# A recurrent memory in compact 32x32 blocks with a chunk of lead, and a selective scan that prepares each batch during the steps of another

**Trace summary.** The page is one execution under the profiler, slowest core; times in us unless marked ns, Lnnn a source line. Parts: engine busy times, 40 slices in busy tenths (PEclk is TensorE's granted clock), DMA queues, the critical chain, the costliest instruction groups (busy, mean ns, idle before and its releaser), DMA issues. The chain is left out here.

```text
span 9409.6 us, 109969 instructions
## 1 busy us (share of the span) xinstructions
PE 6565.9 (70%) x36292; PEld 3470.7 (37%) x36480; DVE 4731.6 (50%) x7361; ACT 3170.9 (34%) x6905; POOL 2124.2 (23%) x2294
## 2 busy tenths in 40 slices
PE   5677665668766787644556999967677666667677
PEld 3666651511244122211112444434244333334343
DVE  4545534356533665677773444444444555444444
ACT  2111023225433354233331122345354333345354
POOL 1222230322133220233341100033142000043241
PEclk7888776768887788877777687889898777788898
DMA  1000010122111110000000322111110000011110
GB/s 39 0 0 0 10 56 2 66 63 63 54 47 63 43 40 14 12 0 0 0 3 12 67 47 46 23 49 37 33 38 20 7 0 0 12 41 33 36 39 26
DMA packets 260733, 267.76 MB, mean 28 GB/s; under 512 B 113312, under 2 KB 190240, under 8 KB 258400
## 3 DMA queue, kind: packets, MB, share of 16 engines
q1 hardware_dynamic: 250080, 241.23, 9.9%
q0 software_dynamic: 10240, 21.25, 0.7%
HBM read 123.56 MB, written 71.66 MB: 21 GB/s over the span
## 5 line engine op out<-in xcount | busy, mean ns | idle before, releaser
L2036 PE MATMUL ps<-s_l2b_hc,ident 128*128 128x512 f32 x512 | 354.3, 830 | 403.2 <-DVE s_l2b_hc L2128 402.7
L2003 POOL TENSOR_TENSOR s_l2b_Bx<-s_l2b_du,s_l2b_B 128x512 f32<-128x512 f32 x256 | 409.8, 1624 | 620.5 <-DVE s_l2b_du L2116 375.1
L1869 DVE TENSOR_REDUCE s_l3l_negmax<-ps 128x4 f32<-128x512 f32 x256 | 175.0, 683 | 743.6 <-PE ps L1710 743.6
L1710 PE MATMUL ps<-s_l3l_qk 64*64 64x64 f32 (+1 forms) x5632 | 297.6, 255 | 289.6 <-DMA s_l3l_qk<-s_l3l_rope 270.6
L2123 DVE TENSOR_TENSOR_SCAN s_l2b_state<-s_l2b_decay,s_l2b_Bx 128x512 f32<-128x512 f32 x256 | 430.7, 1721 | 109.2 <-POOL s_l2b_Bx L2003 109.2
L1800 ACT ACTIVATE s_l3l_probs<-ps,s_l3l_biases,s_l3l_q_inverse 128x128 f32<-128x128 f32 x1024 | 455.6, 463 | 54.1 <-DVE s_l3l_biases L1871 53.6
L1648 POOL TENSOR_TENSOR s_l3l_probs<-s_l3l_probs,s_l3l_inverse 128x512 f32<-128x512 f32 x256 | 266.7, 1042 | 832.7 <-DVE s_l3l_inverse L1850 832.7
L1672 PE MATMUL ps<-s_l3l_hs,s_l3l_wqk 128*128 128x512 f32 x512 | 301.2, 694 | 195.7 <-DVE s_l3l_prod L1824 100.4
L1026 DVE TENSOR_REDUCE s_L3a_negmax<-ps 128x1 f32<-128x128 f32 (+3 forms) x512 | 236.0, 488 | 350.0 <-PE ps L862 347.7
L602 DVE TENSOR_REDUCE s_L1a_negmax<-ps 128x1 f32<-128x512 f32 x512 | 316.3, 681 | 145.2 <-PE ps L464 144.5
L877 PE MATMUL ps<-s_L3a_ks,s_L3a_qs 40*128 40x256 f32 (+3 forms) x1024 | 354.4, 597 | 31.4 <-DVE s_L3a_kvsq L1041 16.5
(11 more groups left out here) (673 smaller groups left out, 16026.0 us busy)
## 6 DMA issues: line engine op xcount, KB each, us to landing
s_l3l_qk<-s_l3l_rope SPq DMA_DIRECT2D x1024, 64.0 KB, 2.0
scratch_rope<-s_L3a_rope SPq DMA_DIRECT2D x32, 512.0 KB, 2.8
s_L3a_qs<-scratch_rope SPq DMA_DIRECT2D x64, 128.0 KB
s_L3a_ks<-scratch_rope SPq DMA_DIRECT2D x64, 128.0 KB
s_L0e_slots<-scratch_sent SPq DMA_DIRECT2D x16, 396.0 KB, 6.8
s_L1e_slots<-scratch_sent SPq DMA_DIRECT2D x16, 396.0 KB, 6.2
scratch_square<-s_L1a_rows SPq DMA_DIRECT2D x24, 256.0 KB, 3.1
scratch_parts<-s_L1a_split SPq DMA_DIRECT2D x16, 384.0 KB, 3.1
```

The lines of the kernel that those rows point to most:

```text
L1710: mm = pe.matmul(out[rows, P * k + at:P * k + at + size], t["qk"][rows, b % 2, c, 64 * m:64 * m + 64], t["qk"][rows, b % 2, 4 + c, key:key ...
L2003: pool.tensor_tensor(t["Bx"][:, n % 2, k, :], t["du"][:, k, :], t["B"][:, n % 2, :], ALU.mult).then_inc(s["bx_ready"], 1)
L2036: pe.matmul(ps[:, 4 + k, :], g["ident"][:, :], t["hc"][:, (n - 1) % 2, k, :], start=(n == 1), stop=(n == STATES)).then_inc(s["summed"], 1)
```

**Old kernel.**

| what | value |
|---|---|
| median of 3 executions | 9413.75 us (9409.73 to 9447.94) |
| profiled execution: its own time / its span | 9411.23 us / 9409.6 us |
| granted TensorE clock over the span | 0.808 |
| memory: first load issued, first VectorE operation of the loop, last addition | 54.83, 139.13, 1165.51 us |
| memory 142 to 1150 us: busy PE / DVE / POOL, granted clock | 714.94 (5106 records) / 525.85 / 252.04 us, 0.81 |
| scan: first load issued, first projection, last addition | 3873.05, 3886.00, 4933.43 us |
| scan 3860 to 4950 us: busy PE / DVE / ACT / POOL, granted clock | 545.32 / 800.84 / 345.26 / 413.92 us, 0.74 |

**Reference program.**

```python
# memory (L0_attn_a): 4 heads of 32, chunks of 64 tokens in the reference
rk = xh / max(norm(xh), 1e-12);  wk = rk shifted by one token;  v = x @ Ww.T
A0 = -where(strict, (wk @ wk.T) * L, 0);  A = inv(eye - A0)
intra = where(strict, (rk @ wk.T) * L, 0)
def step(S, ...):                 # over the chunks, in order
    v_new = A @ v - (A @ wk) @ S
    o = rk_g @ S + intra @ v_new
    S = gamma_C * S + wk_g.T @ v_new
out + (alpha * o) @ Wr.T

# selective scan (L2_attn_b): 256 inner channels, 16 states
xc = silu(causal_conv(x_in));  dt = softplus(dt_raw * w_dt + b_dt)
h = exp(dt * A) * h + dt * B * xc          # token after token
y = (sum over states of h * C + xc * D) * silu(z);  y @ W_out + residual
```

**Modification.** Memory: a head's 32x32 block is a tile of its own, at the head's 32 partitions, so all eight batches fit a 128x256 tile and a product is 32 matmuls of 32x32. The inverse of a chunk of 64 tokens takes nine steps for its two halves, written for the chunk ahead, between the pieces of the current chunk's state. Transposes move to VectorE, output copies to ScalarE, the residual's addition to GpSimd; norms are taken for four batches at once. The PE program is unrolled. Scan: the loop over batches is unrolled and the buffers of a batch are doubled; the next batch's preparation is put between the states of the current one; the convolution becomes four matmuls with diagonal weights; GpSimd and ScalarE wait for `scanned` instead of `hc_ready`. In the cut below, `steps_of` (not shown) holds the former VectorE work of preparation in pieces of two or three operations at states 6 to 13, `finish` two operations for each half instead of three.

```diff
--- before.py
+++ after.py
@@ memory @@
+CHUNK = 2 * SUB
+CHUNKS = T // CHUNK
+STEPS = 9
...
+            def products(out, lhsT, rhs, opens=False, closes=False):
+                for b in range(BATCH):
+                    for r in TILES_OF:
+                        mm = pe.matmul(out(r, b), lhsT(r, b), rhs(r, b), start=not closes and (b == 0 or not opens), stop=not opens and (b == BATCH - 1 or not closes))
+                return mm
...
+            def inverse(k, a, i):
+                pe.wait_ge(s[f"taken{a}"], count(k, STEPS, i))
+                if i == 0:
+                    pe.wait_ge(s["next_keys"], count(k, 1, 1))
+                    mm = products(lambda r, b: ps[r, a, 64 * b:64 * b + SUB + 1], lambda r, b: t["Kn"][r, b, SUB * a:SUB * a + SUB], lambda r, b: t["Kn"][r, b, SUB * a:SUB * a + SUB + 1])
+                elif i % 2:
+                    mm = products(lambda r, b: ps[r, 2 + a, cols(b)], lambda r, b: t["NT"][r, a, b, :], lambda r, b: t["TT"][r, a, 0, b, :])
+                elif i < STEPS - 1:
+                    mm = products(lambda r, b: ps[r, 2 + a, cols(b)], lambda r, b: t["TT"][r, a, 1, b, :], lambda r, b: t["P1"][r, a, b, :])
+                else:
+                    mm = products(lambda r, b: ps[r, 2 + a, cols(b)], lambda r, b: t["P1"][r, a, b, :], lambda r, b: t["TT"][r, a, 1, b, :])
+                mm.then_inc(s[f"products{a}"], 1)
...
+            def state(c, i):
+                if i == 0:
+                    pe.wait_ge(s["state_ready"], START + c * 3)
+                    pe.wait_ge(s["keys_ready"], START + c * 5 + 2)
+                    products(vr, half("K", 0), of("S")).then_inc(s["vr_ready"], 1)
+                elif i == 1:
+                    new_values(c, 0)
+                elif i == 2:
+                    update(c, 0)
+                elif i == 3:
+                    output(0)
+                    products(vr, half("K", 1), of("S"), opens=True)
+                    pe.wait_ge(s["state_ready"], START + c * 3 + 1)
+                    products(vr, of("KG"), of("gU"), closes=True).then_inc(s["vr_ready"], 1)
+                elif i == 4:
+                    new_values(c, 1)
+                elif i == 5:
+                    update(c, 1)
+                elif i == 6:
+                    output(1)
...
+            for i in range(STEPS):
+                inverse((0, 0), 0, i)
+                inverse((0, 0), 1, i)
+            for c in range(CHUNKS):
+                for i in range(STEPS):
+                    if c + 1 < CHUNKS:
+                        inverse((c, 1), 0, i)
+                        inverse((c, 1), 1, i)
...
+            def inverse(own, k, a, i):
+                T1, Tt, P1 = t["TT"][:, a, 0, :, :], t["TT"][:, a, 1, :, :], t["P1"][:, a, :, :]
+                done = (s[f"taken{a}"], count(k, STEPS, i + 1) - START)
+                vec.wait_ge(s[f"products{a}"], count(k, STEPS, i + 1))
+                gram = lambda at: ps[:, a, :].rearrange("p (b m) -> p b m", b=BATCH)[:, :, at:at + SUB]
+                if i == 0:
+                    for out, n in ((T1, 0), (Tt, 1), (t["NT"][:, a, :, :], 2)):
+                        own(vec.tensor_tensor(out, gram(0), spread(t["masks"][:, n, :]), ALU.mult))
+                    own(vec.tensor_tensor(T1, T1, spread(table(EYE)), ALU.add))
+                    own(vec.tensor_tensor(Tt, Tt, spread(table(EYE)), ALU.add), *done)
+                elif i % 2:
+                    own(vec.tensor_tensor(P1, lower(2 + a), spread(table(LEV2 + i // 2)), ALU.mult), *done)
+                    if i == STEPS - 2:
+                        own(vec.tensor_tensor(t["I"][:, a, :, :], gram(1), spread(t["masks"][:, 2, :]), ALU.mult))
+                elif i < STEPS - 1:
+                    own(vec.tensor_tensor(T1, T1, lower(2 + a), ALU.subtract))
+                    own(vec.transpose(flat(Tt), flat(T1)), *done)
+                else:
+                    own(vec.tensor_tensor(t["F"][:, a, :, :], Tt, lower(2 + a), ALU.subtract), *done)
...
+            with vec.Fori(0, CHUNKS - 1) as c:
+                own = Chain(vec, s["vec"], c, INVERSE_OWN + STATE_OWN, before)
+                for i in range(STEPS):
+                    for a in range(2):
+                        inverse(own, (c, 1), a, i)
+                    state(own, c, i)
...
@@ selective_scan @@
+    def side_work(b, n):
+        items = []
+        if n == 2 and b:
+            items.append(("out", b - 1))
+        if b + 1 == BATCH:
+            return items
+        return items + prepared(b + 1, n)
+    def prepared(b, n):
+        return {0: [("in", b, 0), ("in", b, 1)], 1: [("in", b, 2), ("in", b, 3)], 3: [("conv", b, 0), ("conv", b, 1)], 4: [("rows", b)], 5: [("u", b)]}.get(n, [])
...
+            for G in range(STEPS):
+                b, n = divmod(G, STATES)
+                if n == 0:
+                    pool.wait_ge(s["du_ready"], START + b * 2 + 2)
+                pool.wait_ge(s["b_taken"], START + G + 1)
+                for k in range(2):
+                    if G >= 2:
+                        pool.wait_ge(s["scanned"], START + 2 * (G - 2) + k + 1)
+                    pool.tensor_tensor(t["Bx"][:, n % 2, k, :], t["du"][:, b % 2, k, :], t["B"][:, n % 2, :], ALU.mult).then_inc(s["bx_ready"], 1)
...
+                elif what == "conv":
...
+                    for tap in range(4):
+                        mm = pe.matmul(out, t["taps"][:, item[2], tap, :], t["padded"][:, item[2], tap:tap + T], start=(tap == 0), stop=(tap == 3))
...
+            for G in range(STEPS):
+                b, n = divmod(G, STATES)
+                for k in range(2):
+                    vec.wait_ge(s["bx_ready"], START + 2 * G + k + 1)
+                    vec.wait_ge(s["decay_ready"], START + 2 * G + k + 1)
+                    if G:
+                        vec.wait_ge(s["hc_ready"], START + 2 * (G - 1) + k + 1)
+                    vec.tensor_tensor_scan(t["state"][:, k, :], t["decay"][:, n % 2, k, :], t["Bx"][:, n % 2, k, :], 0.0, ALU.mult, ALU.add).then_inc(s["scanned"], 1)
+                if n == 0 and b:
+                    finish(b - 1)
+                for k in range(2):
+                    vec.wait_ge(s["scanned"], START + 2 * G + k + 1)
+                    vec.wait_ge(s["bc_ready"], START + 2 * G + 2)
+                    if G >= 2:
+                        vec.wait_ge(s["summed"], START + 2 * (G - 2) + k + 1)
+                    vec.tensor_tensor(t["hc"][:, n % 2, k, :], t["state"][:, k, :], ps[:, 2 + n % 2, :], ALU.mult).then_inc(s["hc_ready"], 1)
+                if n == 2 and b:
+                    add_out(b - 1)
+                if b + 1 < BATCH:
+                    if n == 13:
+                        for k in range(2):
+                            taken(vec, ("conv", b + 1, k))
+                    steps_of(b + 1, n)
```

More of the change, by code:

```diff
@@ L1138, in _ @@
         @block.gpsimd
         def _(pool):
[L1140 to L1144, removed]
+            pool.memset(t["rk"][:, :, 0:1], 0.0).then_inc(s["cleared"], 1)
+            pool.memset(t["rk"][:, :, T + 1:T + 1 + CHUNK], 0.0).then_inc(s["cleared"], 1)
+            pool.memset(t["S"][:, :, :], 0.0).then_inc(s["cleared"], 1)
@@ new lines, in _, with keys_of_next, keys_of_state @@
+            pool.wait_ge(s["cleared"], START + 3)
+            def keys_of_next(k):
+                for a in range(2):
+                    pool.wait_ge(s[f"products{a}"], count(k, STEPS, 1 - STEPS))
+                c, ahead = k
+                pool.tensor_copy(t["Kn"][:, :, :], t["rk"][:, :, bass.ds(c * CHUNK + ahead * CHUNK, CHUNK + 1)]).then_inc(s["next_keys"], 1)
+            def keys_of_state(k):
+                c, ahead = k
+                at = lambda shift, n: bass.ds(c * CHUNK + (ahead * CHUNK + shift), n)
+                pos = lambda n: table(POS).rearrange("p (o m) -> p o m", o=1).broadcast_to([P, n, SUB])
+                pool.wait_ge(s["vr_ready"], count(k, 2, 0))
+                pool.tensor_copy(t["K"][:, :, :], t["rk"][:, :, at(0, CHUNK)]).then_inc(s["keys_ready"], 1)
+                pool.tensor_tensor(t["KG"][:, :, :], t["rk"][:, :, at(SUB, SUB)], pos(BATCH), ALU.mult).then_inc(s["keys_ready"], 1)
+                pool.wait_ge(s["u_ready"], count(k, 2, 0))
+                for sub in range(2):
+                    pool.tensor_tensor(t["RG"][:, :, SUB * sub:SUB * sub + SUB], t["rk"][:, :, at(SUB * sub + 1, SUB)], pos(BATCH), ALU.mult).then_inc(s["keys_ready"], 1)
+                tail = col(GTAIL).rearrange("p (o m) -> p o m", o=1).broadcast_to([P, BATCH, CHUNK])
+                pool.tensor_tensor(t["KT"][:, :, :], t["kt"][:, :, at(0, CHUNK)], tail, ALU.mult).then_inc(s["keys_ready"], 1)
@@ L1145, in _, with residual @@
+            def residual(b):
+                pool.tensor_tensor(x[:, batch_cols(b)], x[:, batch_cols(b)], h[:, batch_cols(b)], ALU.add).then_inc(s["added_h"], 1)
             pool.wait_ge(s["rk_ready"], START + BATCH)
-            pool.wait_ge(s["v_taken"], START + BATCH)
```

(244 more changed lines are left out.)

405 lines of the change are left out of this document (118 added, 287 removed).

**After the run.** The edit saved 8.4% of the run time.

The changed kernel takes 8637.9 us, median of four executions (8629.56 to 8644.0). A fourth execution of the kernel before moves its median to 9421.1 us; the ratio of after to before is estimated at 0.9164, with a 95% interval of 0.9142 to 0.9186. The profiled execution's own time is 8637.36 us, its span 8635.3 us, at a granted clock of 0.804.

The account below looks back on a forecast made before the run. Both stages were taken as chains with no engine full; afterwards TensorE was to bound the memory chunks and VectorE to run the scan without pauses. Savings of 545 and 210 us gave 9414 - 755, near 8660 us, between 8450 and 8900.

Parts of the forecast that it names:

- The memory stage: Memory stage: 32x32 tiles and the inverse off the state's chain end it near 620 us instead of 1166, about 545 less.
- start, first load to first inverse: Memory stage, before the first inverse: shrinks from 84 to about 73 us.
- first inverse: Memory stage, the inverse ahead of the first pass: adds about 40 us.
- seven passes: Memory loop: seven chunks of 29 products of 32 small matmuls, TensorE-bound, 65 us each with allowance, 455 us.
- last state: Memory stage, the state after the seven chunks: 30 us.
- end: Memory stage, what follows the last state: 10 us.
- 30 ns a record in another stage: Pitch seen in local attention, applied to the memory loop: 1.9 us a product of 64 records, 56 us a chunk.
- milder rival: Memory loop: TensorE held back by fetching its unrolled program, near 100 us a chunk and 8900 us; no separate chance given.
- eight 3.35 us reciprocals becoming two: Memory stage's start: the reason given for its shrinking from 84 to about 73 us.
- The scan: Selective scan: a batch falls from 131.4 to 100 us, about 210 us less over eight batches, first preparation exposed.
- without those pauses: Scan: VectorE no longer idles 44 us between batches; 16 states of about 4.9 us plus some 20 us a batch.
- The slower case: Memory loop: 928 small matmuls at 0.28 us make a chunk 260 us, time near 10250 us; slower given 0.03.

**Why the total came near the forecast, and most of its terms did not.**

**The main cause.** The memory stage brings 630 of the 774 us. With the scan put back alone the kernel took 8779.9 us: against 9421.1 us before, memory gives about 641 us, and against 8637.9 us the scan gives 142. A pass of 64 tokens in the memory loop fell from 126.3 to 53.7 us, and in it TensorE's busy time from about 90 to 28 us and VectorE's from 66 to 18 us (from 714.94 and 525.85 of 1008 us before, 187.28 and 120.79 of 355 us after). That fits the compact blocks, which leave out the zeros of the 128x128 blocks; no run put the large blocks back alone, so what the blocks give and what the moved copies and transposes give is not parted. What sets the pace of a pass now is the loading of TensorE's program, one packet of 16.4 KB every 3.66 us.

**The memory stage, forecast 545 us less, measured 630: the pass was mis-sized, and its limit wrongly named.** The forecast also added up its own terms wrongly. Counted from the stage's first load at 54.8 us they end at 663 us and not at the 620 that it wrote, so they give 503 us less, and 8700 us in all.

| term, us | forecast | measured |
|---|---|---|
| start, first load to first inverse | 73 | 44.1 |
| first inverse | 40 | 31.7 |
| seven passes | 455 | 376.2 |
| last state | 30 | 16.4 |
| end | 10 | 13.5 |

The pass is the largest miss. The forecast put a small product at 1.9 us, from 30 ns a record in another stage, and a pass at 56 us, or 65 with an allowance. It came out at 53.7 us, but not in that way: a record takes 13.4 ns inside a burst, 0.86 us for a product's 64; the rest is pauses of 1.8 us after every 128 records. A pass has 29 products of 32 matmuls, each matmul two records on TensorE; its 1856 records are 14.5 such blocks, and at one packet of 16.4 KB every 3.66 us that is 53 us. That bursts and pauses together come to 28.9 ns a record, close to the 30 taken from the other stage, is luck. The forecast's milder rival, program loading, was the mechanism, at half its forecast price (100 us a pass). Half the instructions for the same columns brought a pass of 28.2 us and 8435 us in all. Half the columns in as many instructions left it at 54.3 us. In the changed kernel a packet landed in 95 of 97 pauses. The Trainium skill, "Runtime: NRT & Kernel Launch", section "Instruction fetch mechanics", says that instructions come in 16 KiB blocks of 256, and the 16.4 KB packets agree; the Trainium skill also calls the crossing of a block "mostly hidden", and there this trace differs: 164 of 355 us were pauses, and the measurement decides.

**The start.** The norm takes 4.0 us a batch, from one key multiplication to the next, where it took 7.2, and the first inverse follows the last key multiplication by 2.2 us where it took 12.4. The forecast had only the eight 3.35 us reciprocals becoming two, and took 11 us for it, though the six that go are 20 us by themselves.

**The interleaving of inverse and state saves nothing as it stands.** With the inverse issued whole ahead of the state the kernel took 8642.0 us and a pass 54.1 us. The forecast counted moving the inverse off the state's chain among the causes; while loading sets the pace, that chain is hidden either way.

**The scan, forecast 210 us less, measured 142: the state was mis-sized.** The preparation did move under the states, and a batch fell from 131.4 to 109.2 us, not 100. The forecast let VectorE run "without those pauses", at 4.9 us a state. Its scans and multiplications take (389.9 + 160.6) / 128 = 4.3 us a state, and it waits 154.7 / 128 = 1.2 us more, 5.5 in all. Why B (the factor that GpSimd multiplies with) and the decay come late was shown only in part. Letting ScalarE take the next batch's side products one state later left 156.0 us of waiting and took 8664.9 us; TensorE then waited 38.0 us for ScalarE, so this does not clear the order of the side work. Splitting the convolution's 7.03 us on TensorE over two states, with the two products behind it a state later, took 19.3 us of the waiting away and 23 us off the stage, with 8625.1 us in all, a difference the whole time cannot be told by. What makes up the remaining 135 us is open. A second cost was not tried: the scans run beside GpSimd's multiplications, and where a pair of scans takes 2.33 us undisturbed the mean pair took 389.9 / 128 = 3.0 us; what that costs the stage no run shows.

**The sum**, 8660 us forecast and 8637.9 measured, is close by luck: the memory stage gave 85 us more than the forecast wrote (127 more than its own terms) and the scan 68 us less.

**The slower case**, small matmuls that neither overlap nor shorten at 0.28 us each, did not arise: 27 ns a matmul inside a burst. The Trainium skill, "TensorEngine Tiling (Array Packing)", section "Key Properties", has tiles work in parallel. A record's own duration in this loop is 236 ns at a pitch of 13.4 ns, which agrees with overlap; how much of that is tiles and how much the ordinary pipeline, no run parts.

**What to carry to other kernels.**

When large matmuls are cut into many small ones in straight-line code, count instructions as well as columns: here 256 TensorE instructions (128 matmul records and their weight loads) cost about 3.7 us, with 16 columns a matmul as with 32. A row of "issue" pauses at a fixed count of records, with an instruction packet for each, is the mark of it; half as many matmuls of twice the width took 203 us off here. Work placed under another batch's steps can hold up engines that take it in order: cutting one block of 7.03 us in two freed 19 of 155 us of waiting. When a wait merely changes its named engine after an edit, as when ScalarE's work was moved, look at who now waits for whom.

**What the runs showed of the hardware that was not expected.**

- A pass of 1856 matmul records was paced by its instructions: 97 packets of 16.4 KB in 355 us, 4.5 GB/s, and 94 pauses of 1.75 us on average; with half the instructions in the same products the packets still came every 3.7 us (median), and the pass took 28.2 us.
- The granted clock stayed at 0.50, the 1.2 GHz level, through the whole loop of 1.9 us bursts and 1.8 us pauses; with half the instructions it was 0.85 on average, and the old loop had 0.81.
- Matmuls of 16 columns filled bursts as long as those of 32: 181 against 187 us busy.
